# A decoder layer on one core: residual and moments of the second norm per tile, and another order of the first query, key and value projections

### What does this kernel compute?

```python
# 1. attention over the first axis (16 positions), 16 heads of 16, causal
x = x + attn(layernorm(x), weight_qkv, weight_out)
# 2. cross attention per batch n of 16: layernorm(x)[n] and ctx[n] as (128 channels, 256 positions), 16 heads of 8
def xattn(target, source, target_mask, source_mask, Wq, bq, Wk, bk, Wv, bv):
    q = einsum('oc,bct->bot', Wq, target) + bq[None, :, None]
    k = einsum('oc,bcs->bos', Wk, source) + bk[None, :, None]
    v = einsum('oc,bcs->bos', Wv, source) + bv[None, :, None]
    dot = einsum('bhdt,bhds->bhts', q, k) / sqrt(HEAD_DIM)
    mask = target_mask[:, :, :, None] * source_mask[:, :, None, :]
    amap = softmax(mask * dot - (1.0 - mask) * 1e6, axis=-1) * mask
    return einsum('bhts,bhds->bhdt', amap, v)
x = x + xattn(layernorm(x), ctx, mask, mask, ...)
# 3. SwiGLU feed-forward, int weights, hidden 704
x = x + ffn(layernorm(x))
```

### Which lines change?

The residual is added by VectorE as each tile leaves stage 1: `x` is loaded once more in the layout of the tiles, three tiles ahead; the sum goes by DMA into `x_all` itself. Its moments are made there too, on the tile; GpSimd raises the variance to -1/2 per tile, and mean and factor go by a second small DMA into `ln2` in the layout of the batches. The groups after stage 1 are gone. In stage 1 the copy of the output projection by ScalarE is gone, the query copy stands in the second group of exponentials, and the key product no longer waits for it. In stage 2 the value projection and what follows from it run eight slots sooner, the context loads as well; batch 1 has its key at slot -13 and its query at -9, and VectorE makes `xn2` and the query's remainders for batches 0 and 1. Query and key products have semaphores of their own, and the filler products differ.

```diff
+def q_due(slot, offset):
+    n = due(slot, offset)
+    if n == 1:
+        return None
+    return 1 if slot - offset == 3 else n
+def k_due(slot, offset):
+    n = due(slot, offset)
+    if n == 1:
+        return None
+    return 1 if slot - offset == 7 else n
...
-        y_all, _ = part(wide, 4 * E, [P, L, E])
+        x_tile = views(wide, 4 * E, [P, E], RING)
+        ln2 = sb("ln2", [P, L, 2])
...
+            def x_tiles(n):
+                sp.dma_start(x_tile[n % RING][:], x_pos[N8 * n:N8 * n + N8, :, :]).then_inc(sem(f"x_tile_loaded{n % RING}"), 16)
...
                 if y:
+                    if n == TILES - 2:
+                        for late in (10, 11, 12):
+                            ln2_placed(late)
+                    elif n == TILES - 1:
+                        ln2_placed(13)
+                        ln2_placed(14)
+                    elif n >= 4:
+                        ln2_placed(n - 4)
                     sp.wait_ge(sem("y1_ready"), n + 1)
-                    sp.dma_start(y_all[N8 * n:N8 * n + N8, :, :], y1[r][:]).then_inc(sem(f"y_placed{r}"), 16)
+                    sp.dma_start(x_all[N8 * n:N8 * n + N8, :, :], y1[r][:]).then_inc(sem(f"y_placed{r}"), 16)
+                    if n + RING < TILES:
+                        x_tiles(n + RING)
+                    if n == TILES - 1:
+                        ln2_placed(n)
...
+            def ln2_placed(n):
+                sp.wait_ge(sem("rstd2_set"), n + 1)
+                sp.dma_start(ln2[N8 * n:N8 * n + N8, :, :], mv1[:, n, :]).then_inc(sem("ln2_placed"), 16)
...
-                n = due(t, -22)
+                n = due(t, -30)
                 if n is not None and n >= RING:
                     inputs(n)
...
-                if t in (1, 2, 3, 5, 6, 7, 9):
+                if t in (2, 3, 5, 6, 7, 9):
                     keep_busy(1, 256)
...
-                n = due(t, 1)
-                if n is not None:
-                    if n:
-                        pe.wait_ge(sem("nm2_lo_set"), n)
+                n = due(t, -7)
+                if n is not None:
+                    if n >= 2:
+                        pe.wait_ge(sem("nm2_lo_set"), n - 1)
+                    elif n == 1:
+                        pe.wait_ge(sem("kf_set"), 3)
                     else:
-                        pe.wait_ge(sem("kf_set"), 3)
+                        pe.wait_ge(sem("qf_set"), 2)
...
-                n = due(t, -12)
+                n = q_due(t, -12)
                 if n is not None:
                     pe.wait_ge(sem("xn2_set"), n + 1)
...
-                    last = mm(bank[6][:, 0:E], wq2[:], xn2[n % RING][:], start=True, stop=True)
-                m = due(t, -20)
+                    mm(bank[6][:, 0:E], wq2[:], xn2[n % RING][:], start=True, stop=True).then_inc(sem("q_full"), 1)
+                m = k_due(t, -20)
...
-                if n is None and m == 0:
+                if t == -20:
+                    keep_busy(1, 512)
+                elif m == 1:
+                    keep_busy(3, 512)
+                elif n in (0, 1):
                     keep_busy(4, 512)
-                elif n == 0:
-                    keep_busy(8, 512)
...
                     for h in range(4):
+                        if h == 2 and g == 1 and a:
+                            q_copied()
...
-                if y:
-                    at_least(act, sem(f"y_placed{yr}"), 16 * y[0])
-                    nc.scalar.copy(y1[yr][:], bank[1][:, E:2 * E]).then_inc(sem("y1_ready"), 1)
...
+                def summed():
+                    yn, yr = number(y), y[1]
+                    dve.wait_ge(sem("y1_full"), yn + 1)
+                    if a:
+                        dve.wait_ge(sem("v1_set"), number(a) + 1)
+                    dve.wait_ge(sem(f"x_tile_loaded{yr}"), 16 * (y[0] + 1))
+                    at_least(dve, sem(f"y_placed{yr}"), 16 * y[0])
+                    v.tensor_tensor(y1[yr][:], bank[1][:, E:2 * E], x_tile[yr][:], ALU.add).then_inc(sem("y1_ready"), 1)
+                def stats():
+                    v.bn_stats(stats1[:, yn, :], y1[y[1]][:]).then_inc(sem("stats2_set"), 1)
+                def moments():
+                    v.bn_aggr(mv1[:, yn, :], stats1[:, yn, :]).then_inc(sem("mv2_set"), 1)
+                    dve.wait_ge(sem("mv2_set"), yn + 1)
+                    v.tensor_scalar(mv1[:, yn, 1:2], mv1[:, yn, 1:2], EPS, None, ALU.add).then_inc(sem("var2_set"), 1)
...
                 if a:
                     n = number(a)
-                    dve.wait_ge(sem("q1_set"), n + 1)
+                    dve.wait_ge(sem("qk1_full"), n + 1)
...
                 if a:
-                    for g in range(1, 4):
-                        row_max(g)
+                    row_max(1)
+                if y:
+                    summed()
+                if a:
+                    row_max(2)
+                if y:
+                    stats()
+                if a:
+                    row_max(3)
+                if y:
+                    moments()
...
-                if t == -14:
+                if t == -13:
                     for r in range(RING):
                         dve.wait_ge(sem(f"y_placed{r}"), 16 * len(range(r, TILES, RING)))
-                    added(0)
...
-                    added(1)
-                if -11 <= t < -8:
-                    added(t + 13)
+                    dve.wait_ge(sem("ln2_placed"), 16 * TILES)
+                    for q in range(2):
+                        v.tensor_scalar(xn2[q][:], x_all[:, q, :], ln2[:, q, 0:1], ln2[:, q, 1:2], ALU.subtract, ALU.mult
+                                        ).then_inc(sem("xn2_set"), 1)
...
+            for n in range(TILES):
+                pool.wait_ge(sem("var2_set"), n + 1)
+                g.tensor_tensor(mv1[:, n, 1:2], mv1[:, n, 1:2], minus_half[:, 0:1], ALU.pow).then_inc(sem("rstd2_set"), 1)
```

More of the change, by code:

```diff
@@ L44 @@
 FIRST_SLOT, LAST_SLOT = -20, SLOTS * (L - 1) + 34
-LN2_GROUPS = ((0, 1), (1, 4), (4, 8), (8, 12), (12, 16))
 def place(i):
@@ L242, in _ @@
                 sp.dma_start(dst, src).then_inc(sem("w3_loaded"), 16)
+            def x_tiles(n):
+                sp.dma_start(x_tile[n % RING][:], x_pos[N8 * n:N8 * n + N8, :, :]).then_inc(sem(f"x_tile_loaded{n % RING}"), 16)
+            for n in range(RING):
+                x_tiles(n)
+            sp.wait_ge(sem("xn1_set"), L)
             def stage1(at):
@@ L272, in stage2 @@
                         sp.dma_start(qs[r][row:row + 65:64, :, :], src[r][:]).then_inc(sem(f"max2_placed{r}"), 16)
-                n = due(t, -7)
+                n = q_due(t, -7)
                 if n is not None:
@@ L330, in stage2 @@
                     sp.dma_start(num[r][:], heads[:, 0:DH2, :]).then_inc(sem(f"o_loaded{r}"), 16)
-                n = due(t, -9)
+                n = q_due(t, -9)
                 if n is not None:
@@ L407, in turn @@
                         pe.wait_ge(sem("kw1_set"), number(a) + 1)
+                        pe.wait_ge(sem("q1_set"), number(a) + 1)
                     for h in range(4):
@@ L530, in stage2 @@
                     else:
+                        pe.wait_ge(sem("vt_set"), 2)
                         pe.wait_ge(sem("kf_set"), 4)
@@ L571, in stage2 @@
                 if n is not None:
-                    if n + 2 < L:
-                        pe.wait_ge(sem("vt_set"), n + 3)
+                    if n + 3 < L:
+                        pe.wait_ge(sem("vt_set"), n + 4)
                     elif n + 1 < L:
@@ L603, in stage2 @@
                     elif n >= 2:
-                        pe.wait_ge(sem("vt_set"), n - 1)
+                        pe.wait_ge(sem("vt_set"), n)
                     else:
-                        pe.wait_ge(sem("kf_set"), n + 1)
-                    last = mm(bank[6][:, 0:E], wq2[:], xn2[n % RING][:], start=True, stop=True)
-                m = due(t, -20)
+                        pe.wait_ge(sem("kf_set"), 2)
+                        at_least(pe, sem("qf_set"), n)
+                    mm(bank[6][:, 0:E], wq2[:], xn2[n % RING][:], start=True, stop=True).then_inc(sem("q_full"), 1)
+                m = k_due(t, -20)
                 if m is not None:
                     pe.wait_ge(sem(f"c_loaded{m % RING}"), 16 * (m // RING + 1))
-                    last = mm(bank[6][:, E:2 * E], wk2[:], c_in[m % RING][:], start=True, stop=True)
-                if n is not None or m is not None:
-                    last.then_inc(sem("qk_full"), 1)
-                if n is None and m == 0:
+                    if m == 1:
+                        pe.wait_ge(sem("kf_set"), 1)
+                    elif m == 2:
+                        pe.wait_ge(sem("vt_set"), 1)
+                    mm(bank[6][:, E:2 * E], wk2[:], c_in[m % RING][:], start=True, stop=True).then_inc(sem("k_full"), 1)
+                if t == -20:
[3 more added lines that the diff above has]
+                elif n in (0, 1):
                     keep_busy(4, 512)
-                elif n == 0:
-                    keep_busy(8, 512)
```

(78 more changed lines are left out.)

### What does the profiler show before the change?

The page is one execution under the profiler, slowest core; times in us unless marked ns, Lnnn a source line. Parts: engine busy times, 40 slices in busy tenths (PEclk is TensorE's granted clock), DMA queues, the critical chain, the costliest instruction groups (busy, mean ns, idle before and its releaser), DMA issues.

```text
span 563.2 us, 12826 instructions
## 1 busy us (share of the span) xinstructions
PE 503.8 (89%) x4783; PEld 343.3 (61%) x4783; DVE 405.0 (72%) x700; ACT 342.9 (61%) x1042; POOL 179.6 (32%) x232
## 2 busy tenths in 40 slices
PE   6899999999876557789999999999999999999967
PEld 3668878878643323336666666666656666665556
DVE  7578778778738546668887887878789788775332
ACT  3578788788841214766676676676667666556511
POOL 3799500000005423333442452352353343021110
PEclk9999999999998666959999999999999999999998
DMA  8651000000303354545646646645745663421120
GB/s 252 223 120 52 20 13 20 20 11 22 76 20 96 73 150 113 143 124 149 174 116 152 185 109 162 180 123 135 187 130 138 168 174 96 100 77 54 34 66 19
DMA packets 66669, 60.18 MB, mean 107 GB/s; under 512 B 5872, under 2 KB 60976, under 8 KB 66608
## 3 DMA queue, kind: packets, MB, share of 16 engines
q1 hardware_dynamic: 65872, 57.27, 38.7%
q0 software_dynamic: 736, 2.10, 1.6%
HBM read 31.83 MB, written 25.17 MB: 101 GB/s over the span
## 4 chain that ended last, share of the span: by engine, by line
PE 42%; DMA 17%; ACT 16%; issue 8%; DVE 8%; POOL 4%; SPq 4%; POOLq 0%; DVEq 0%; ACTq 0%
ACT small L686 11%; PE bank L491 9%; DMA o_dram<-ints 7%; PE bank L482 6%; PE bank L504 5%; PE score L434 5%; DMA small<-o_dram 4%; PE score L520 3%; PE bank L544 3%; DMA rows<-in_ctx 3%; ACT wide L757 2%; PE bank L409 1%; POOL small L1139 1%; ACT small L793 1%; POOL small L1118 1%
## 5 line engine op out<-in xcount | busy, mean ns | idle before, releaser
L757 ACT ACTIVATE wide<-bank 128x512 f32<-128x512 f32 x256 | 139.1, 597 | 58.5 <-PE bank L544 57.4
L978 DVE TENSOR_REDUCE nmax<-score 128x4 f32<-128x1024 f32 x128 | 154.5, 1216 | 12.6 <-PE score L520 11.7
L482 PE MATMUL bank<-wide,va 128*16 128x256 f32 x1024 | 67.5, 394 | 4.3 <-issue 1.2
L544 PE MATMUL bank<-qs,turned 56*128 56x256 bf16 x512 | 54.1, 279 | 4.3 <-ACT wide L757 3.2
L491 PE MATMUL bank<-small,w_gate 128*128 128x128 f32 x352 | 51.2, 289 | 5.2 <-DVE mid L928 3.0
L520 PE MATMUL score<-turned,qs 56*128 56x256 bf16 x512 | 53.6, 291 | 0.0
L491 PEld LDWEIGHTS bank<-small,w_gate 128*128 128x128 f32 x352 | 43.6, 194 | 15.6 <-ACT small L746 6.8
L925 DVE SCALAR_TENSOR_TENSOR small<-small,bank 128x256 f32<-128x256 f32 x44 | 18.1, 412 | 43.8 <-ACT small L726 43.5
L504 PE MATMUL bank<-w_down,mid 128*128 128x256 f32 x168 | 46.3, 398 | 3.4 <-DVE mid L928 3.3
L491 PE MATMUL bank<-small,w_up 128*128 128x128 f32 x352 | 48.4, 281 | 0.0
L1118 POOL TENSOR_TENSOR small<-small 128x256 f32<-128x256 f32 x16 | 10.7, 670 | 116.8 <-ACT small L793 116.7
(11 more groups left out here) (141 smaller groups left out, 988.7 us busy)
## 6 DMA issues: line engine op xcount, KB each, us to landing
o_dram<-ints SPq DMA_DIRECT2D x16, 512.0 KB, 5.4
turned<-k_dram SPq DMA_DIRECT2D x32, 224.0 KB
qs<-q_dram SPq DMA_DIRECT2D x32, 224.0 KB
k_dram<-small SPq DMA_DIRECT2D x16, 384.0 KB, 3.7
q_dram<-small SPq DMA_DIRECT2D x16, 384.0 KB, 3.4
small<-o_dram SPq DMA_DIRECT2D x32, 128.0 KB, 2.7
x_all<-in_x SPq DMA_DIRECT2D x4, 512.0 KB, 5.6
wide<-small SPq DMA_DIRECT2D x16, 128.0 KB
```

Of the source, the lines that this page charges most:

```text
L482: last = mm(bank[6][32 * g:32 * g + 2 * DH2, s * E:(s + 1) * E], va[n % RING][:, kt, 8 * s + 4 * quad + g, :], prob2[quad][:, g, s, kt * E ...
L544: last = mm(bank[4 + s][:, kt * E:(kt + 1) * E], ks[r][rows, k, kt * P:(kt + 1) * P], qs[r][rows, k, :], start=True, stop=True)
L757: nc.scalar.activation(prob2[quad][:, k % 4, s, :], bank[4 + s][:], ACT.Exp).then_inc(sem("prob2_ready"), 1)
L978: v.tensor_reduce(nmax2[r].rearrange("p (s k a) -> p k s a", s=2, k=SLOTS)[:, k], score[k % 2].rearrange("p s (a t) -> p s a t", a=2), AX_ ...
```

### How fast was the old version?

| | |
|---|---|
| time, median of 3 executions | 570.44 us (567.27 to 572.51) |
| profiled execution, its own time | 565.04 us |
| its span | 563.2 us |
| PE busy | 503.8 us (89%) |
| DVE busy | 405.0 us (72%) |
| ACT busy | 342.9 us (61%) |
| POOL busy | 179.6 us (32%) |

### Did it help?

New time over old: 1.0116, so slower.

| | before | after |
|---|---|---|
| time, median of 20 executions each | 567.08 us (563.19 to 572.51) | 573.61 us (568.74 to 575.84) |
| ratio to before, 95% interval | | 1.0116 (1.0095 to 1.0136) |
| profiled execution, span | 563.2 us | 571.9 us |
| PE, DVE, ACT, POOL busy | 503.8, 405.0, 342.9, 179.6 us | 502.0, 407.8, 339.8, 177.7 us |
| last output projection of stage 1 starts | 163.60 us | 185.23 us |

The kernel became slower by 1.16%. The work is hardly more: the busy times of the engines moved by about 3 us at most. Two large amounts stand against each other. Stage 1 ends 21.6 us later (185.23 - 163.60); everything behind it is 12.9 us shorter (399.6 - 386.7); 8.7 us remain in the spans.

What follows compares the result with a forecast made beforehand. First attention was taken as all engines stepping together, steady second-attention batches as bound by TensorE. 570.4 us, plus 6.5 for the first attention, minus 20 (22 before a small give-back) at the second's start, gave 557 us, between 546 and 567.

Steps and rivals of the forecast that it cites:

- its chain no longer sets the period: First attention: ScalarE loses a copy and a 0.45 us wait on the query copy, so it stops setting the tile's pace.
- VectorE's work: First attention: sum, statistics, aggregation and epsilon add about 1.1 us per tile; most of the delay reaches the period.
- The whole effect on stage 1: First attention: about 0.5 us more per tile, over 13 tiles, +6.5 us.
- The first scores: Start of second attention: scores start about 9 us sooner, as TensorE no longer stands behind batch 1's projection.
- The waits for context and mask: Second attention, after its first scores: earlier values and loads remove waits of 3.94, 4.41 and 5.00 us: 13 us.
- The strongest way to the other side: Both attentions: 1.5 us more for each of 15 tiles, only 8 us won, 585 us; slower was given 0.07.

### Why was the prediction wrong?

The main cause: the change moved ScalarE's copy of the query into the middle of the exponentials and made it wait for VectorE's key product. Before, the key product waited for the copy. VectorE reaches that product late, and the change put the sum and the moments of a tile ahead of it. ScalarE then stands still for 1.94 us in each tile, the tile takes 10.09 instead of 8.50 us, and stage 1 ends 21.6 us later. All that follows stage 1 is 12.9 us shorter, which doesn't make up for it. With the old order of the copy put back alone, the tile takes 8.89 us and the kernel 557.18 us, 2.15% less than before, where the change has 1.16% more.

**The step that failed** is the one on ScalarE: "its chain no longer sets the period". It took the copy of the output projection and a wait of 0.45 us off ScalarE, and missed the new wait on the key product. Yet ScalarE's exponentials were 43.9% of the chain between 100 and 135 us of the kernel before, and VectorE had no part in it: whatever holds ScalarE up there holds the tile up. The text on the change says only that the product no longer waits for the copy; the whole diff shows the reverse wait:

```diff
+                def q_copied():
...
+                    n = number(a)
+                    act.wait_ge(sem("kw1_set"), n + 1)
```

With the numbers of the trace before it could have been priced: the key product started at 121.38 us and took 0.68 us, so it ended at 122.06 us; six exponentials of 0.345 us from 118.81 us bring ScalarE to the copy at 120.88 us. That is a wait of 1.2 us before anything is added to VectorE; measured, with nothing but the copy's new place in the kernel before, it was 0.99 us, and the kernel took 1.53% longer (9.13 us a tile). Together with the rest of the change it costs more than the parts: 0.63 us for the order and 0.39 us for the rest make 1.02 us, measured are 1.59 us. In the new order one goes round in a ring: the copy at 118.03 us, ten exponentials, TensorE's scores, VectorE's first row maximum at 123.12 us, its key product at 127.39 us, the next copy at 128.12 us. Work of VectorE ahead of the product lengthens that ring in full: 0.96 us a tile (10.09 - 9.13) for 0.83 us more busy time (7.67 - 6.84); the transfers that the change adds in stage 1 are in this too and were not tried apart. With the statistics and moments moved behind the product, the wait was 1.32 us and the tile 9.47 us.

**VectorE's work** was sized well: 1.1 us a tile were expected, 0.92 us more busy time was measured (0.64 us with the old order, 7.39 - 6.75). That most of it reaches the period, at 0.5 us a tile, is what the kernel with the old order of the copy shows: 0.39 us. The whole effect on stage 1 was forecast at 6.5 us and was 21.6 us; with the old order the last output projection starts at 168.88 us, 5.3 us later than before.

**The first scores** were to start about 9 us sooner. Counted from the last output projection they start 8.6 us sooner: right. TensorE no longer stands behind the norm of the other batches, which had held it for 7.73 us: 5.3 us of the gain lie between the issue of the first query loads and the scores (9.5 to 4.2 us), the other 3.3 us ahead of that issue.

**The waits for context and mask**, 13 us, did leave the chain, as forecast, but the gain was not 13 us. From the first scores to the point where SyncE issues the row maxima of batch 2, another 7.3 us were won, and then 3.0 us were lost again; with the 8.6 us in front that is 12.9 us, where 20 were counted. This term was mis-sized too. Queries and keys of the first batches are stored and loaded over the queue of SyncE, which issues a load only when its store has landed (store at 205.81 us, 4.18 us, load at 210.01 us), and 4.18 and 5.04 us of that, behind the first scores, are now on the chain where context was. And the time won in front is not all kept. Between batches 2 and 5, 2.3 us were lost at nearly the same granted clock (0.96 and 0.95); there TensorE's down projection waited 3.1 us for VectorE instead of 0.8 us. With the loads alone put back to their old slots the first batches came up to 3.7 us later, and the end 0.2 us; but of what these late loads caught up with, about 2 us are TensorE's shorter busy time (58.11 instead of 60.19 us) at a higher granted clock (1.00 instead of 0.95). The mistake is to add up waits of a chain as if nothing stood close behind them. Why VectorE comes late to the down projection is open, and so is how much of the 12.9 us belongs to the earlier value projection.

**The strongest way to the other side** in the forecast was 1.5 us more a tile through VectorE's chain and new waits, and early batches that wait for transfers of queries, 585 us in all. Its size in stage 1 was nearly met (1.59 us), but the wait that made it was ScalarE's, which it doesn't name. Of its second part the waits for queries came; the 8 us that it left as gain were 12.9 us.

**The agreement of 557.18 us** with the predicted 557 us, once the copy has its old order, is luck in part. In the spans of the profiled executions stage 1 cost 5.3 us there and the rest gained 12.1 us, where 6.5 and 20 us had been counted; that is a gain of 6.8 us and not of 13.5 us. The forecast started from 570.4 us, the median of three executions, whereas the profiled one of the kernel before took 565.04 us.

Two sections of one page bear on this. The Trainium skill, in "PSUM — Partial Sum Buffer", section "PSUM bank collisions raise a hardware error", says that two engines must not touch one bank and quadrant at once, two reads included. The query and the key lie in one bank, and by that rule one of the two readers must wait; all kernels here order them, in the changed one the copy starting 0.04 us after the product's end (127.39 + 0.69 to 128.12), so no run here shows a collision. The same page, in "Engine vs sequencer instructions", calls the queues of ScalarE and VectorE strict FIFO; the trace agrees: ten exponentials stood behind the copy for 1.94 us, and for the last 0.93 us of it all their scores and row maxima were there (the last maximum ended at 127.19 us).

### What carries over to other kernels?

When a diff turns round which of two engines waits for the other, work out at what time each reaches the shared point and price the new wait by itself: an in-order engine that waits in the middle of its own critical work passes the wait on to all that follows. Put added work behind the operation that another engine waits for; with statistics and moments moved there, a tile took 0.62 us less. And take the waits of a chain at their sum only if the next chain is known to be far behind.

### What did the runs show that was not expected?

No engine was full in the ring that set the pace: in the slow tile of 10.09 us ScalarE was busy for 6.76 us, VectorE for 7.67 us and TensorE for 8.73 us. And two changes to one loop did not add: 0.63 and 0.39 us apart, 1.59 us together.

The small transfer of the last tile's mean and factor (128 rows of 8 bytes, between two places of on-chip memory) was issued at 188.34 us, and VectorE's step that needs it started at 191.51 us:

```profile
186.85 0.61 SPq L280 DMA_DIRECT2D x_all<-small  x1
...
188.34 0.61 SPq L294 DMA_DIRECT2D ln<-mv  x1
...
191.51 0.74 DVE L1069 TENSOR_SCALAR rows<-x_all,ln 128x256 f32<-128x256 f32 x2 [0.81 <-DMA ln<-mv]
```

That is 3.2 us for one kilobyte, part of the 18.9 us between stage 1 and the first scores. A transfer of 128 KB stood 1.5 us ahead of it on the same queue, so how much of the 3.2 us is its own isn't shown.
